# Attention kernel: softmax normalisation moved from token layout to feature layout

**Profiler page.** How to read it: one execution, slowest core, us unless ns; L and a number is a source line. 1 busy time by engine, 2 the same in 40 slices (tenths; PEclk the granted TensorE clock), 3 DMA queues, 4 the chain that set the end, 5 groups by cost and what they waited for, 6 DMA issues and landing times.

```text
span 768.6 us, 16594 instructions
## 1 busy us (share of the span) xinstructions
PE 693.6 (90%) x5328; PEld 571.2 (74%) x5328; DVE 405.4 (53%) x1323; ACT 435.5 (57%) x859; POOL 260.8 (34%) x289
## 2 busy tenths in 40 slices
PE   3589999998989899999999999999999999999983
PEld 2577778676767778888888888878787777777652
DVE  2266557565655754435353535352526777668522
ACT  2256667565665765555645655554545766576440
POOL 4635335323332442314040514132222554451111
PEclk9779999998999999999999999999999999999986
DMA  3555554439444534223241515141424544544010
GB/s 108 98 110 116 129 132 103 87 85 248 84 99 124 126 79 118 71 77 90 56 103 42 138 36 139 43 140 41 132 43 125 139 87 133 141 91 93 15 43 14
DMA packets 83427, 74.52 MB, mean 97 GB/s; under 512 B 16048, under 2 KB 82480, under 8 KB 83360
## 3 DMA queue, kind: packets, MB, share of 16 engines
q1 hardware_dynamic: 79968, 68.19, 37.2%
q10 hardware_dynamic: 2272, 2.95, 1.3%
q0 software_dynamic: 1120, 2.53, 1.1%
HBM read 28.69 MB, written 6.29 MB: 46 GB/s over the span
## 4 chain that ended last, share of the span: by engine, by line
PE 75%; ACT 9%; issue 6%; DVE 4%; DMA 3%; POOL 2%; SPq 1%; ACTq 0%; DVEq 0%; POOLq 0%
PE ps_a L419 13%; PE ps_o L519 12%; PE ps_s L462 10%; PE ps_t L504 9%; PE ps_d L585 7%; PE ps_d L574 7%; PE ps_d L548 4%; PE ps_t L500 4%; ACT probs L868 3%; PE ps_d L531 2%; PE ps_d L555 2%; ACT hid L882 2%; DVE qf L661 2%; DMA k_second<-k_parts 2%; PE ps_a L482 1%
## 5 line engine op out<-in xcount | busy, mean ns | idle before, releaser
L868 ACT ACTIVATE probs<-ps_t 128x512 f32<-128x512 f32 x384 | 223.8, 598 | 207.3 <-PE ps_t L504 205.5
L679 DVE CUSTOM_DVE_ANT_0 ps_s<-ps_s,bias 128x256 f32<-128x256 f32 x384 | 155.5, 447 | 154.5 <-PE ps_s L462 151.5
L673 DVE TENSOR_REDUCE mx<-ps_s 128x2 f32<-128x512 f32 x192 | 132.1, 688 | 133.0 <-PE ps_s L462 132.7
L504 PE MATMUL ps_t<-q_stack,k_first 100*128 100x256 f32 x384 | 113.7, 378 | 0.0
L519 PE MATMUL ps_o<-probs,v_c 128*32 128x256 f32 x1536 | 103.3, 415 | 0.7 <-ACT probs L868 0.7
L462 PE MATMUL ps_s<-k_second,q_stack 96*128 96x256 f32 x384 | 92.8, 324 | 7.7 <-DVE mx L679 7.7
L504 PE MATMUL ps_t<-q_stack,k_second 100*128 100x256 f32 x384 | 80.6, 292 | 15.5 <-ACT probs L868 15.5
L462 PE MATMUL ps_s<-k_first,q_stack 96*128 96x256 f32 x384 | 84.9, 304 | 5.3 <-ACT k_first L841 5.0
L997 POOL COPY bias_c<-bias_a 128x512 bf16<-128x512 bf16 x24 | 14.7, 611 | 215.6 <-issue 143.7
L462 PEld LDWEIGHTS ps_s<-k_first,q_stack 96*128 96x128 f32 x384 | 60.7, 196 | 26.8 <-issue 21.9
L504 PEld LDWEIGHTS ps_t<-q_stack,k_first 100*128 100x128 f32 x384 | 75.8, 197 | 5.0
(11 more groups left out here) (109 smaller groups left out, 1056.2 us busy)
## 6 DMA issues: line engine op xcount, KB each, us to landing
q_stack<-q_parts SPq DMA_DIRECT2D x144, 128.0 KB, 3.2
k_second<-k_parts SPq DMA_DIRECT2D x144, 128.0 KB, 3.6
x_wait<-res SPq DMA_DIRECT2D x16, 256.0 KB, 2.8
xq<-x_wait SPq DMA_DIRECT2D x16, 256.0 KB, 3.2
xkv<-in_ctx SPq DMA_DIRECT2D x16, 256.0 KB, 3.8
res<-x_wait SPq DMA_DIRECT2D x16, 256.0 KB, 2.7
raw<-in_mask SPq DMA_DIRECT2D x16, 256.0 KB, 4.2
xq<-in_x SPq DMA_DIRECT2D x16, 128.0 KB, 2.9
```

The lines of the kernel that those rows point to most:

```text
L504: last = mm(ps_t[slot % 2][:, k * TOKENS:(k + 1) * TOKENS], k_stack[0:MAX_ROWS, pair_of(slot), k * P:(k + 1) * P], q_stack[j][c.p][0:MAX_R ...
L673: nc.vector.tensor_reduce(mx[b.p][:, :, place[0], place[1], place[2]], ps_s[slot % 2][:].rearrange("p (t q) -> p t q", t=HALVES), AXIS.X, ...
L679: nc.vector.tensor_tensor_reduce(at, at, bias[b.p][:, q], 1.0, -HUGE, ALU.add, ALU.max, mx[b.p][:, q, place[0], place[1], place[2]:place[2 ...
L868: nc.scalar.activation(probs[:, block_of(slot), slot % BLOCK_SLOTS], ps_t[slot % 2][:], ACT.Exp, scale=SCALE).then_inc(exp_done, 1)
```

**Starting point.**

| What | Before |
|---|---|
| median of 3 runs | 768.23 us (761.42 to 769.01) |
| the profiled execution: its time, its span | 770.43 us, 768.6 us |
| TensorE matmul busy | 693.6 us (90%), x5328 |
| TensorE weight load busy | 571.2 us (74%) |
| VectorE busy | 405.4 us (53%), x1323 |
| ScalarE busy | 435.5 us (57%), x859 |
| GpSimd busy | 260.8 us (34%) |
| chain that ended last, by engine | TensorE 75%, ScalarE 9%, issue 6%, VectorE 4%, DMA 3% |
| granted TensorE clock, mean | 0.957 of full speed |
| `k_second<-k_parts`, 128 KB within SBUF | x144, median 3.6 us from issue to landing |

**Computes.**

```python
q, k, v = split_heads(xq @ Wq + bq), split_heads(xkv @ Wk + bk), split_heads(xkv @ Wv + bv)
prob = softmax(where(mask, q @ k.T / sqrt(16), -1e9))
out  = merge_heads(prob @ v) @ Wo + bo
stage 0:  x = x + out
stage 1:  x = x + out;  x = x + (relu(x @ W1 + b1) @ W2 + b2)
stage 2:  x = layer_norm(out + residual) * gamma + beta     # no q, k, v, o biases
```

**Patch.** The constant columns of `v_c` now alternate with the value columns, so that numerators and row sums come out in alternating partitions. Two transfers within SBUF for each unit (`copy_ctx`, one for each block of 8 heads) move every pair of partitions into one: numerators in `hid[:, 0:2]`, row sums in `hid[:, 2:4]`. VectorE inverts the row sums in four pieces of 128x128 and multiplies 128x512 once; the output projection reads the product. The turns, `take_ctx` and their PSUM traffic are gone. The value bias is multiplied into the output projection's weights once for each of stages 0 and 1 and added to the output bias (`fold`, `fold_out`). On ScalarE the eviction of k stands in slot 7 instead of 6, its cast alone in slot 8, GpSimd's low part of k in slot 9, and within a slot the exponential now comes ahead of `take_v`, `set_k_first`, `part_q`, `take_k` and `split_x`. Stage 2's output projection moves from slot 6 to 8 and its normalisation parts by one to two slots.

```diff
@@ -45,14 +45,14 @@
 
 
 AT = {
-    "pe_turn_sums": (3, 3), "dve_normalise": (3, 3), "pe_turn_ctx": 5, "act_take_ctx": 5,
-    "pe_project_out": ((9, 9), (6, 6), (6, 6)), "dve_residual": (10, 7), "dve_norm": 7, "pool_rstd": 9,
-    "dve_norm_out": (11, 14, 15), "pe_hidden": (9, 10, 10, 11), "act_relu": (9, 10, 10, 11),
+    "dve_invert": ((4, 5, 6, 7), (3, 3, 4, 4), (4, 5, 6, 6)), "dve_normalise": (8, 5, 7),
+    "pe_project_out": ((9, 9), (6, 6), (8, 8)), "dve_residual": (10, 7), "dve_norm": 9, "pool_rstd": 10,
+    "dve_norm_out": (12, 14, 15), "pe_hidden": (9, 10, 10, 11), "act_relu": (9, 10, 10, 11),
     "pe_ffn_out": (12, 13, 14, 14), "dve_ffn_residual": (14, 15),
     "act_max_hi": (8, 0), "dve_max_lo": (9, 1), "pe_turn_max": (10, 3), "act_take_max": (10, 3),
     "pe_weigh": (8, 0), "act_take_sums": (9, 1),
     "pool_bias": 1, "pool_hand_over": 14, "pool_bias_t": 14, "pe_count": 3, "dve_some": 3,
-    "pe_q": (4, 4), "dve_take_q": 4, "act_part_q": 5, "pool_lo_q": 6, "pe_k": (5, 5), "act_take_k": 6, "pool_lo_k": 8,
+    "pe_q": (4, 4), "dve_take_q": 4, "act_part_q": 5, "pool_lo_q": 6, "pe_k": (5, 5), "act_take_k": 7, "act_part_k": 8, "pool_lo_k": 9,
     "act_k_first": (13, 4), "pe_v": (12, 13), "act_take_v": 1, "act_x_hi": 14, "pool_x_lo": 14,
 }
 SCALE = HEAD ** -0.5
...
@@ -232,11 +232,10 @@
         v_c = two("v_c", [P, HALVES, HEADS, 32])
         sums = sb("sums", [P, GROUPS, TOKENS])
 
-        rcp = sb("rcp", [P, HALVES, HEADS])
         res = two("res", [P, HALVES, TOKENS])
         hid = sb("hid", [P, HIDDEN // P, TOKENS])
-        ctx_tok = hid[:, 0:HALVES]
-        ctx_feat = hid[:, HALVES:2 * HALVES]
+        ctx_feat = hid[:, 0:HALVES]
+        row_sums = hid[:, HALVES:2 * HALVES]
         stats = sb("stats", [P, HALVES, 6])
         aggr = sb("aggr", [P, HALVES, 2])
         var_eps = sb("var_eps", [P, HALVES])
...
@@ -299,6 +299,10 @@
                 i = "qkv".index(c)
                 return w1[:].rearrange("p t (n e) -> p (t n) e", e=WIDTH)[:, HALVES * i:HALVES * (i + 1)]
             return wo[0][:] if c == "k" else w_land[:]
+
+        def by_row(v):
+
+            return v[:].rearrange("p m s (r z) -> p m s r z", z=2)
 
         def feat(ap):
             return ap.rearrange("(t p) q -> p t q", p=P)
...
@@ -358,6 +362,13 @@
                 sp.dma_start(q_stack[j][c.p][STACK_ROWS:MAX_ROWS].bitcast(F32),
                              m_rows[:].bitcast(F32)).then_inc(m_ready[j][c.p], 16)
 
+            def copy_ctx(c, j):
+
+                reached(sp, sums_out, c, BLOCKS, j + 1)
+                apart(sp, sp_passed)
+                sp.dma_start(hid[j * P // 2:(j + 1) * P // 2, 0:2 * HALVES], sums[:, 2 * j:2 * j + 2]
+                             ).then_inc(ctx_ready[c.p], 16)
+
             def load_res(d):
                 landed(sp, stored, d, 16, back=1)
                 apart(sp, sp_passed)
...
@@ -392,6 +405,8 @@
                                  ).then_inc(stored[d.p], 16)
 
             def step(e, a, b, c, d):
+                if d.valid:
+                    copy_ctx(d, 1)
                 if c.valid:
                     copy_max(c, 1)
                 if d.valid:
...
                     copy_stacks(a, 1)
                 if d.valid:
                     store(d)
+                if c.valid:
+                    copy_ctx(c, 0)
 
             load(Unit(0, 0, 0))
             load_mask(Unit(0, 0, 0))
...
@@ -522,26 +537,21 @@
                                       start=(k == 0), stop=(k == HALVES - 1), tile_position=(0, 32 * i))
                 last.then_inc(pv_mm, 1)
 
-            def turn_sums(d, q):
-
-                if q == 0:
-                    reached(pe, sums_out, d, 2, 2)
-                    reached(pe, d_done, d, 1, 1, back=1)
-                for g in range(GROUPS):
-                    last = nc.tensor.transpose(ps_d[q][:, g * P:(g + 1) * P], sums[:, g, q * P:(q + 1) * P], ident[:])
-                last.then_inc(sums_turned, 1)
-
-            def turn_ctx(d):
-                reached(pe, normed, d, 2, 2)
-                for f in range(HALVES):
-                    for q in range(HALVES):
-                        last = nc.tensor.transpose(ps_d[0][:, f * TOKENS + q * P:f * TOKENS + (q + 1) * P],
-                                                   ctx_tok[:, q, f * P:(f + 1) * P], ident[:])
-                last.then_inc(ctx_turned, 1)
+            def fold(s):
+
+                pe.wait_ge(first_in, 16 * FIRST)
+                if s:
+                    pe.wait_ge(folded, s)
+                for m in range(HALVES):
+                    for k in range(HALVES):
+                        last = mm(ps_d[0][:, m:m + 1], wo[s][:, k, m * P:(m + 1) * P], col(s, "v")[:, k:k + 1],
+                                  start=(k == 0), stop=(k == HALVES - 1))
+                last.then_inc(fold_mm, 1)
 
             def project_out(d, m):
                 if m == 0:
-                    reached(pe, ctx_out, d, HALVES, HALVES)
+                    reached(pe, normed, d, 1, 1)
+                    reached(pe, d_done, d, 1, 1, back=1)
                 w_out = wo[d.stage]
                 if d.stage < 2:
                     for k in range(HALVES):
...
@@ -589,16 +599,11 @@
 
             def step(e, a, b, c, d):
                 for k in range(HEADS):
-                    if d.valid and k == AT["pe_turn_ctx"]:
-                        turn_ctx(d)
                     if a.valid and k == AT["pe_count"]:
                         count_blocked(a)
                     for j, of in ((0, b), (1, c)):
                         if of.valid and k == AT["pe_turn_max"][j]:
                             turn_max(of, j, a)
-                    for q in range(HALVES):
-                        if d.valid and k == AT["pe_turn_sums"][q]:
-                            turn_sums(d, q)
                     for m in range(HALVES):
                         if a.valid and k == AT["pe_q"][m]:
                             project_q(a, m)
...
@@ -628,11 +633,16 @@
                             if k == AT["pe_ffn_out"][piece]:
                                 ffn_out(d, piece)
 
+            def all_of_first():
+                pe.wait_ge(wo_in, 16)
+                fold(0)
+
             def all_of_late():
                 pe.wait_ge(late_in, 16 * LATE)
+                fold(1)
 
             pe.wait_ge(const_set, CONSTS)
-            run_steps(pe, step, {1: lambda: pe.wait_ge(wo_in, 16), 4: all_of_late})
+            run_steps(pe, step, {1: all_of_first, 4: all_of_late})
 
 
         @block.vector
...
@@ -642,7 +652,7 @@
             for half in range(2):
                 nc.vector.memset(sign[half * 64:(half + 1) * 64], 2.0 * half - 1.0).then_inc(const_set, 1)
             for p in range(2):
-                nc.vector.memset(v_c[p][:, :, :, HEAD:32], 1.0).then_inc(const_set, 1)
+                nc.vector.memset(by_row(v_c[p])[:, :, :, :, 1], 1.0).then_inc(const_set, 1)
 
             def set_some(a):
 
...
@@ -685,17 +695,24 @@
                 nc.vector.tensor_tensor(mx_parts[:, :, :, 1], mx[c.p][:, :, j], mx_parts[:, :, :, 0].bitcast(F32),
                                         ALU.subtract).then_inc(max_lo, 1)
 
-            def normalise(d, q):
-                reached(dve, sums_turned, d, HALVES, q + 1)
-                reached(dve, normed, d, 2, 2, back=1)
-                nc.vector.reciprocal(rcp[:, q], ps_d[q][:].rearrange("p (s c) -> p s c", c=32)[:, :, HEAD]
-                                     ).then_inc(rcp_set, 1)
-                reached(dve, ctx_turned, d, 1, 1, back=1)
-                reached(dve, rcp_set, d, 2, q + 1)
-                of = ps_d[q][:].rearrange("p (s c) -> p s c", c=32)[:, :, 0:HEAD]
-                to = ctx_tok[:, q].rearrange("p (s r) -> p s r", r=HEAD)
-                nc.vector.tensor_tensor(to, of, rcp[:, q, :, None].broadcast_to([P, HEADS, HEAD]),
-                                        ALU.mult).then_inc(normed, 1)
+            def invert(d, piece):
+
+                if piece == 0:
+                    landed(dve, ctx_ready, d, 32)
+                h, o = divmod(piece, 2)
+                at = row_sums[:, h, o * P:(o + 1) * P]
+                nc.vector.reciprocal(at, at).then_inc(rcp_set, 1)
+
+            def normalise(d):
+                reached(dve, rcp_set, d, 4, 4)
+                nc.vector.tensor_tensor(ctx_feat, ctx_feat, row_sums, ALU.mult).then_inc(normed, 1)
+
+            def fold_out(s):
+
+                dve.wait_ge(fold_mm, s + 1)
+                to = col(s, "o")
+                nc.vector.tensor_tensor(to, ps_d[0][:, 0:HALVES], to, ALU.add).then_inc(folded, 1)
+                dve.wait_ge(folded, s + 1)
 
             def residual(d):
                 reached(dve, o_mm, d, 1, 1)
...
@@ -776,13 +793,15 @@
                             set_max_lo(of, j)
                     if a.valid and k == AT["dve_some"]:
                         set_some(a)
-                    for q in range(HALVES):
```

(53 more changed lines are left out.)

**Forecast.** The prediction took TensorE, busy 90% of the span, to bound the kernel where the change acts. From 768 us it took 31 for turns and 15 for waits, added 12 for stalls and 4 at the end: 738 us, range 718 to 764.

**After the run.** Slower: a run takes 8.4% more time than it did.

The changed kernel takes 829.17 us (median of 4 runs, 826.55 to 831.27) against 767.84 us before: ratio 1.084, 95% interval 1.0792 to 1.0888. It is 8.4% slower. The profiled execution took 826.55 us, its span is 824.7 us.

The account below looks back on a forecast made before the run.

Parts of the forecast that it names:

- 31 us for the turns taken from TensorE's chain: All 24 units: eight turns of the sums and four of the context leave TensorE's chain, 1.31 us a unit, 31 us.
- 15 us were to come back from ScalarE: TensorE's waits for exponentials (15.5 us) and the evicted context (10.7 us): some 15 of those 26 us come back.
- The reciprocal was forecast at 0.8 to 1.2 us: VectorE, each reciprocal of 128 elements a partition: 0.8 to 1.2 us, 3 to 5 us a unit, wedged between row maxima.
- 12 us were charged for stalls: TensorE held up by VectorE's reciprocals ahead of row maxima and q's eviction: 0.5 us a unit, 12 us.
- The transfer was read as arriving just in time: Transfers within SBUF, off the path: they land in a median of 3.6 us, just in time for the first reciprocal.
- the strongest way to end slower: VectorE becomes the limit through longer reciprocals or a late transfer: 2.5 us lost a unit, 786 us; slower by over 1%: 0.11.
- 46 us of gain: Whole kernel: the gain set against VectorE's 60 us loss in the slower case, from turns (31 us) and ScalarE's waits (15).
- 4 us were charged for the end: Last unit: transfer, four reciprocals and product stand in a row, 4 us added.

**Why the prediction was wrong.**

The forecast was 738 us, 718 to 764; the time was 829.17 us. The main cause of the loss is VectorE. In each of 24 units it gained four reciprocals of 128 columns, 0.93 us each (87 us busy in all), with a wait for two transfers ahead of the first, in the slots in which TensorE next needs q, row maxima and the normalised product from VectorE. With each reciprocal cut to 16 columns the kernel took 788.10 us, with the wait moved behind them 805.09 us, with both 785.50 us, so that 44 of the 61 us come back.

**The sum began with 31 us for the turns taken from TensorE's chain. That step failed first.** The 12 turns took 1.31 us a unit and lay on the chain that ended last, but they filled time in which TensorE would have waited for VectorE anyway: eight ended as VectorE finished `some` (its marker of tokens with any key left by the mask, which q is multiplied by), four as it took q out of PSUM. Leaving 9 of the 12 out of the kernel before, 23.6 us of work, gave 4.3 us (762.47 against 766.74; by the interval of the ratio 1.5 to 8.6), and the wait for q grew from 2.3 to 13.1 us, one in each unit. An engine's own busy time on the chain was read as time that ends with the work. What was not asked is when the operand of the next instruction would have been ready.

**15 us were to come back from ScalarE.** The waits themselves went as forecast: for exponentials 15.5 us fell to 1.1 us, and the context's eviction, 10.7 us, is gone. But in the changed kernel TensorE came to wait for the product on VectorE for 23.1 us and for `v_c`, which now stands behind the exponential, for 12.1 us. ScalarE's new order alone made the kernel before 9.5 us slower (775.03 against 765.54); taken back in the changed kernel it gave 5 us, with overlapping intervals. So the 12.6 us by which that order alone cut the waits for exponentials did not shorten the kernel: other waits, for `v_c`, row maxima and the evicted context, took their place. The order brought one more thing that the forecast did not have: GpSimd's work on k moved beside VectorE's product in six units of stage 0, which made the product 1.66 us in place of 0.69 us and TensorE wait 7.2 us for it.

**The reciprocal was forecast at 0.8 to 1.2 us and took 0.93 us.** The size of the new work was right. Its price was not: 12 us were charged for stalls, 0.5 us a unit, while shortening the reciprocals alone gave 41 us, 1.7 us a unit. VectorE was busy only 53% before, but its idle time did not lie in these slots: from 125.04 to 130.72 us of the kernel before, while `some`, q and the old reciprocals were done, it was busy 4.92 of 5.68 us. In the changed kernel's stage 1 it waits 1.28 us for the transfer, inverts for 1.76 us and takes q after that, so TensorE stands for 2.09 us. Moving stage 1's reciprocals behind q's eviction made it 838.35 us: the wait for q halved to 14.5 us, and the one for the product grew from 10.5 us in stages 0 and 1 to 28.1 us. So it is not one unlucky slot: of the two places tried in stage 1, neither had room for 3.5 us of reciprocals between the arrival of the sums and the projection.

**The transfer was read as arriving just in time, from a median of 3.6 us for copies of 128 KB.** The new ones carry 256 KB and land after a median of 4.6 us, up to 11.8 us, and VectorE waited 35.7 us for them. That price was named in the strongest way to end slower, with row maxima queued behind the wait, but sized at 786 us in all and given a chance of 0.11. The mechanism was the right one. Its 786 us set 60 us of VectorE's delay against 46 us of gain. That the whole measured loss, 61 us, is near those 60 is chance: taking both of VectorE's costs out gave back 44 us, and the kernel was then still 19 us slower than before, so the 46 us of gain did not show.

**4 us were charged for the end; from unit 24 on the kernel took 102.7 us against 86.4 us.** The last unit runs alone, and everything in it is in a row. The changed kernel's timeline there:

```profile
796.86 0.59 ACT L896 COPY sums<-ps_o 128x512 f32<-128x512 f32 x1 [3.61 <-PE ps_o L534]
...
798.38 1.20 SPq L369 DMA_DIRECT2D hid<-sums  x2
...
804.50 3.39 DVE L704 RECIPROCAL hid<-hid 128x128 f32<-128x128 f32 x4 [6.69 <-DMA hid<-sums]
807.92 0.69 DVE L708 TENSOR_TENSOR hid<-hid 128x512 f32<-128x512 f32 x1
```

From the evicted sums at 797.45 us (796.86 and 0.59) to the projection's operand at 808.61 us there are 11.2 us. The transfer is even issued late, at 798.38 us, since the queue's program first stores the unit before. In the kernel before, the last sums were evicted at 748.23 us, the first reciprocal started at 748.97 us and the second half was normalised at 750.44 us; the turns back and ScalarE's eviction followed, and the projection began at 752.41 us, 4.2 us after the sums. The new path is thus 7 us longer here; the other 9 us of this stretch lie between the start of unit 24 and the last sums (74.9 us of pipeline to their eviction's start, against 65.5 us), and no run took them apart.

What stays open: with reciprocals and wait both out the kernel still took 19 us more than the kernel before. The two profiled spans differ by 13 us: ten more in units 20 to 24, ten more after unit 24, four more in stage 1, and ten fewer in units 4 to 12. In units 20 to 24 TensorE waits some 2.1 us a unit for a row maximum that stands behind VectorE's own wait for GpSimd's `rstd`, which is 1.4 us a unit against 0.5 us before. The changed kernel moves that stage's slots, but no run moved them back alone, so this is read from the trace and not shown. ScalarE's order is a rival for these units, since alone it made them 10 us longer in the kernel before; but taken back in the changed kernel it returned only 0.9 us there.

**What to carry to other kernels.**

Before work is taken from the engine that is busiest, look at what its next instruction would wait for: here 23.6 us of matmuls came out for 4.3 us, because they ran in the time in which another engine prepared the next operand. Work moved onto a half-idle engine is priced by the slots where it stands and by what queues behind it there, not by the engine's share of busy time. And a wait placed in the program of an engine that releases others costs those others; if a transfer has to be waited for, put the wait where nothing urgent is behind it, and leave room for the last unit, where nothing hides it.

**What the runs showed of the hardware.**

A stall of TensorE can cost more than its length. In the run with stage 1's reciprocals moved, the granted clock was 1.00 before a wait of 2.55 us, and 0.56 and 0.50 in the two stretches after it; eight matmuls took 3.63 us in place of 1.99 us. The clock fell to 0.50 in this way in all eight units of that stage, after waits of 2.55 to 2.90 us; in the changed kernel it fell to 0.50 in four of the eight, at waits for q of 2.02 to 3.95 us, and not in the other four, with waits of 1.88 to 2.31 us. Over stage 1's stretch the mean was 1.00 before, 0.97 in the changed kernel and 0.96 with the reciprocals moved. Two windows rows (stretch, its length, busy us and instructions of TensorE's matmuls and weight loads, VectorE, ScalarE and GpSimd, then the granted clock, DMA share and GB/s), of the kernel before and of the changed kernel:

```profile
286.40:581.02 294.62, 287.82 (x2098) 245.66 (x2097) 128.26 (x424) 163.13 (x330) 82.25 (x61) 1.00 0.32 84
```

```profile
288.86:605.67 316.81, 287.48 (x2002) 242.10 (x2000) 149.00 (x433) 158.60 (x314) 82.19 (x61) 0.97 0.39 92
```

TensorE is busy for about as long in both, 288 and 287 us, with the turns gone from the second: the turns were 10.5 us of it (eight units of 1.31 us). With VectorE's wait for the transfers moved behind the reciprocals the clock of this stretch was 1.00 again, and TensorE was busy 280.4 us: the slower clock had eaten some 7 of the 10.5 us. The Trainium skill, "TensorE: Matmul & The Clock Gate", section "HAM oscillation — how this bites in real kernels", describes this pattern, bursts of matmuls with waits between them that restart at the reduced clock; this trace agrees in kind, with the 0.50 after the wait. The page's waits are for DMA and some 3 to 5 us long; here waits of 2.55 to 2.90 us for VectorE did it.

The product of 128x512 takes 0.67 to 0.69 us in 18 units of the changed kernel, and 1.66 or 1.67 us in the six in which it runs beside a GpSimd subtraction. The changed kernel's timeline in stage 0:

```profile
138.27 1.27 POOL L983 TENSOR_TENSOR k_parts<-kf,k_parts 128x512 fp32r<-128x512 f32 x1 [2.40 <-ACT k_parts L835]
...
138.43 1.66 DVE L708 TENSOR_TENSOR hid<-hid 128x512 f32<-128x512 f32 x1
...
140.14 1.99 PE L558 MATMUL ps_d<-hid,wo 128*128 128x256 f32 x8 [1.20 <-DVE hid L708]
```

The product starts 0.16 us after the subtraction, ends 0.55 us after it, and TensorE waits for it. With ScalarE's and GpSimd's slots put back the subtraction of the same unit ran from 132.04 to 133.32 us, and the product behind it was short:

```profile
135.07 0.69 DVE L708 TENSOR_TENSOR hid<-hid 128x512 f32<-128x512 f32 x1
```

The Trainium skill, "SBUF — State Buffer", section "Who interferes with whom", says that a VectorE instruction with two SBUF inputs contends with a GpSimd instruction that reads SBUF, and that the order of issue decides which of two contending instructions is held. The 1.66 us beside 0.69 us, of the one that started second, agree with it.
